# Reordering the passage between a quantized matrix product and a 3-bit linear layer, with x added in halves

**Profile.** One profiled execution on the slowest core, in us unless ns is written; L12 is line 12 of the kernel. 1 busy time (PEld: TensorE's weight loads), 2 busy tenths in 40 slices (PEclk: granted clock), 3 DMA queues, 4 the chain that ended last, 5 costly groups with the idle time before them and its releaser, 6 DMA issues.

```text
span 990.6 us, 11783 instructions
## 1 busy us (share of the span) xinstructions
PE 936.6 (95%) x4856; PEld 435.8 (44%) x4856; DVE 515.7 (52%) x938; ACT 246.4 (25%) x166; POOL 123.1 (12%) x130
## 2 busy tenths in 40 slices
PE   0798999999886999999999999999999999999998
PEld 0354454444333444444444444444444444444443
DVE  5778845548664989673753515435153351531111
ACT  4787674433442222221111001011010110100000
POOL 0000000033200000005222331130311302000000
PEclk9999999999987999999999999999999999999999
DMA  8898867699647631135877846464454654423210
GB/s 316 299 318 302 293 203 237 216 397 367 219 90 146 172 103 42 44 89 209 229 210 187 224 169 159 133 191 112 168 147 140 167 142 146 106 50 77 64 42 32
DMA packets 129112, 172.27 MB, mean 174 GB/s; under 512 B 76080, under 2 KB 78128, under 8 KB 122288
## 3 DMA queue, kind: packets, MB, share of 16 engines
q1 hardware_dynamic: 41136, 85.74, 27.6%
q10 hardware_dynamic: 81216, 52.43, 20.2%
q0 software_dynamic: 6720, 33.56, 9.4%
HBM read 104.60 MB, written 50.33 MB: 156 GB/s over the span
## 4 chain that ended last, share of the span: by engine, by line
PE 74%; DMA 8%; DVE 7%; issue 5%; ACT 4%; POOL 2%; SPq 0%; ACTq 0%; DVEq 0%; POOLq 0%
PE acc L1083 21%; PE acc L1084 21%; PE acc L1082 21%; PE acc L1049 9%; DMA rows<-in_x 3%; POOL W L368 2%; DVE bn_x L636 1%; ACT full L420 1%; ACT full L428 1%; DMA scratch<-in_L_ffn_weight_norm 1%; DMA W<-x_scratch 1%; DMA yT<-in_ctx 1%; DMA W<-in_x 1%; DMA scratch<-in_L_ffn_bias 1%; DVE W L776 1%
## 5 line engine op out<-in xcount | busy, mean ns | idle before, releaser
L1082 PE MATMUL acc<-W,yT 128*128 128x512 f16 x1024 | 388.1, 379 | 0.0
L1083 PE MATMUL acc<-W,yT 128*128 128x512 f16 x1024 | 388.1, 379 | 0.0
L1084 PE MATMUL acc<-W,yT 128*128 128x512 f16 x1024 | 388.1, 379 | 0.0
L1049 PE MATMUL acc<-W 128*128 128x512 f16 x1024 | 233.7, 386 | 1.4 <-DVE resid L690 1.3
L954 DVE SCALAR_TENSOR_TENSOR resid<-acc,drv,resid 128x512 f32<-128x512 f32 x64 | 48.1, 751 | 306.7 <-PE acc L1084 305.9
L1049 PEld LDWEIGHTS acc<-W 128*128 128x128 f16 x1024 | 99.4, 99 | 123.3 <-issue 10.7
L1084 PEld LDWEIGHTS acc<-W,yT 128*128 128x128 f16 x1024 | 100.2, 98 | 120.8
L1082 PEld LDWEIGHTS acc<-W,yT 128*128 128x128 f16 x1024 | 100.2, 98 | 120.6
L1083 PEld LDWEIGHTS acc<-W,yT 128*128 128x128 f16 x1024 | 100.2, 98 | 120.6
L420 ACT ACTIVATE full<-yT,par,drv 128x2048 int16<-128x2048 f32 x32 | 66.8, 2088 | 16.6 <-DMA yT<-in_ctx 14.7
L488 ACT ACTIVATE rows<-full,small 128x2048 f16<-128x2048 f32 x6 | 23.2, 3865 | 188.9 <-DMA yT<-rows 139.4
(11 more groups left out here) (131 smaller groups left out, 583.0 us busy)
## 6 DMA issues: line engine op xcount, KB each, us to landing
yT<-in_ctx ACTq DMA_DIRECT2D x26, 1024.0 KB, 7.6
x_scratch<-resid SPq DMA_DIRECT2D x64, 256.0 KB, 5.3
resid<-x_scratch SPq DMA_DIRECT2D x64, 256.0 KB, 4.0
out<-resid SPq DMA_DIRECT2D x64, 256.0 KB, 2.5
W<-in_x SPq DMA_DIRECT2D x8, 1024.0 KB, 9.4
W<-in_x ACTq DMA_DIRECT2D x8, 1024.0 KB, 7.5
yT<-in_ctx SPq DMA_DIRECT2D x6, 1024.0 KB, 13.4
full<-x_scratch SPq DMA_DIRECT2D x6, 1024.0 KB, 7.4
```

What stands on the lines that cost most here:

```text
L1049: last = nc.tensor.matmul(acc[i][:, :], u1T_rows(s // NC, r, None)[:, t * P:(t + 1) * P], u2[:, s % 2, t, :], start=(t == 0), stop=(t == T ...
L1082: nc.tensor.matmul(acc[bank][:, :], yh, wh, start=(t == 0), stop=False)
L1083: nc.tensor.matmul(acc[bank][:, :], yh, wl, start=False, stop=False)
L1084: last = nc.tensor.matmul(acc[bank][:, :], yl, wh, start=False, stop=(t == T - 1))
```

**Old kernel.**

| what | value |
|---|---|
| median of 3 runs (lowest to highest) | 995.01 us (993.72 to 995.49) |
| the profiled execution: time, span | 992.53 us, 990.6 us |
| TensorE matmul busy | 936.6 us (95%) |
| VectorE, ScalarE, GpSimd busy | 515.7 us, 246.4 us, 123.1 us |
| TensorE busy, granted clock, 270 to 280 us | 5.59 of 10 us, 0.66 |
| TensorE busy, granted clock, 300 to 310 us | 4.89 of 10 us, 0.52 |
| TensorE busy, granted clock, 320 to 330 us | 10.00 of 10 us, 1.00 |

**Reference program.**

```python
x = x + xattn(layernorm(x), ctx)      # x: 2 x 1024 x 2048, ctx: 2 x 2048 x 2048
x = x + ffn(layernorm(x))
# xattn: both operands are rounded to 8 bits (clip(round(v / s + z), 0, 255) - z) * s, then matmul
# ffn:   weights unpacked from 3-bit codes, w = (q / 7) * 2n - n in groups of 32, then x @ w.T + bias
```

**Modification.** The read-backs begin one pair of tiles sooner, behind the last store of the first batch's last step but without a wait for that step's stores. x comes in halves of a row into two buffers and is added in pieces of 512 columns. The packed bytes of the second weight chunk are loaded behind the last store of step 13 instead of the first store of step 14. ScalarE rounds the last context quarter ahead of the first row's high part. VectorE's residuals of the rows (`take_y`) and the load's conversion (`weights_in`) stand at other places between the evictions of the last shift. From the fourth shift on, TensorE spreads the column term behind the first tile instead of the second, and transposes of x in the second and third shift stand behind tiles 0 and 2 instead of 0 and 1.

```diff
 # SyncE
-                        sp.wait_ge(stored[n], 16 * RT)
+                        sp.wait_ge(stored[n], 16 * (RT - 1))
...
-                    if i % 2 == 1 and h in (2 * NC, 2 * NC + 1):
-                        load_y0(2 * (h - 2 * NC) + i // 2)
-                    if i == 0 and h == H1 - 2:
+                    if i % 2 == 1 and 2 * NC - 1 <= h <= 2 * NC + 1 and 0 <= 2 * (h - 2 * NC) + i // 2 + 1 < I:
+                        load_y0(2 * (h - 2 * NC) + i // 2 + 1)
+                    if i == I - 1 and h == H1 - 3:
                         load_weights(1)
 # GpSimd
+            def load_half(q):
+                i, a = q // 2, q % 2
+                if q >= 2:
+                    pool.wait_ge(x_added, 2 * (q - 1))
+                pool.dma_start(x_half[:, a], x_rows[i * P:(i + 1) * P, a * D // 2:(a + 1) * D // 2]).then_inc(half_loaded[a], 16)
+
+            pool.wait_ge(u1T_done, 2 * NT)
+            load_half(0)
+            load_half(1)
             for i in range(I):
-                if i == 0:
-                    pool.wait_ge(u1T_done, 2 * NT)
-                pool.dma_start(x_row, x_rows[i * P:(i + 1) * P, :]).then_inc(x0_loaded, 16)
                 pool.wait_ge(y0_loaded[i], 16)
-                pool.wait_ge(x0_loaded, 16 * (i + 1))
-                pool.tensor_tensor(y0_in[:, i], y0_in[:, i], x_row, ALU.add).then_inc(x_added, 1)
-                pool.wait_ge(x_added, i + 1)
+                for c in range(NC):
+                    a, k = c // 2, c % 2
+                    pool.wait_ge(half_loaded[a], 16 * (i + 1))
+                    part = y0_in[:, i, c * N:(c + 1) * N]
+                    pool.tensor_tensor(part, part, x_half[:, a, k * N:(k + 1) * N], ALU.add).then_inc(x_added, 1)
+                    if k == 1 and i + 1 < I:
+                        load_half(2 * i + a + 2)
+                pool.wait_ge(x_added, NC * (i + 1))
                 save_x1(i, y0_in[:, i])
 # ScalarE
+                    ctx_step(1)
                     if s == B * NC - 2 and j == 1:
                         y_high(0, 0)
-                    ctx_step(1)
 # VectorE
                         take_ctx(h + 2, 1, s + 1, j * 2 + 1)
-                        if s == B * NC - 2 and j == 1:
-                            take_y(0, 0)
                         finish_x1(h, 2, s)
...
-                        for i in range(I):
-                            if (j, i) == (0, 0):
-                                take_y(0, 1)
-                            finish_x1(h, i, s)
-                            if (j, i) == (0, 1):
-                                weights_in(1)
-                            if (j, i) == (0, 3):
-                                take_y(0, 2)
+                        if j == 0:
+                            take_y(0, 0)
+                            finish_x1(h, 0, s)
+                            finish_x1(h, 1, s)
+                            take_y(0, 1)
+                            finish_x1(h, 2, s)
+                            weights_in(1)
+                            finish_x1(h, 3, s)
+                        else:
+                            finish_x1(h, 0, s)
+                            finish_x1(h, 1, s)
+                            take_y(0, 2)
+                            finish_x1(h, 2, s)
+                            finish_x1(h, 3, s)
 # TensorE
-                if (j, i) == (0, 1):
+                if (j, i) == (0, 1 if s < WPREP else 0):
                     spread_columns(s)
...
-                        if s in (1, 2) and i < 2:
-                            transpose_x(h + 2, i)
+                        if s in (1, 2) and i % 2 == 0:
+                            transpose_x(h + 2, i // 2)
```

More of the change, by code:

```diff
@@ L104, in build @@
         bias_0 = wtmp[:, 0:N]
-        x_row = rows[:, :].rearrange("p a n -> p (a n)").bitcast(fp32)
+        x_half = rows[:, :].bitcast(fp32)
         x_piece = [scratch[:, 4 * N:5 * N], norms_2[:, :].rearrange("p o n -> p (o n)")]
@@ L182, in build @@
         spread_ready = sem("spread_ready")
-        x0_loaded = sem("x0_loaded")
+        half_loaded = [sem(f"half_loaded{j}") for j in range(2)]
         piece_loaded = [sem(f"piece_loaded{j}") for j in range(2)]
@@ L374, in load_piece @@
                 if q >= 2:
-                    pool.wait_ge(x_added, I + q - 1)
+                    pool.wait_ge(x_added, I * NC + q - 1)
                 pool.dma_start(x_piece[q % 2], x_rows[y * P:(y + 1) * P, c * N:(c + 1) * N]).then_inc(piece_loaded[q % 2], 16)
@@ L390, in _ @@
                         load_piece(q + 2)
-                pool.wait_ge(x_added, I + (y - I + 1) * NC)
+                pool.wait_ge(x_added, (y + 1) * NC)
                 save_x1(y, y_row)
@@ L714, in y_stats @@
             def y_stats(g, i):
-                dve.wait_ge(x_added, I + (g * I + i - I + 1) * NC)
+                dve.wait_ge(x_added, (g * I + i + 1) * NC)
                 y_partial(y_in[i % 2], i, True)
@@ L907, in step @@
                         for i in y_tiles:
-                            dve.wait_ge(x_added, i + 1)
+                            dve.wait_ge(x_added, (i + 1) * NC)
                             y_partial(y0_in[:, i], i, i == I - 1)
```

**Predicted.** TensorE was taken to bound the kernel, busy 95% of the span. Savings of 5.31 + 1.81 + 1.32 + 7.12 = 15.6 us, against about 1.5 us of new waits, gave 14 us net: 981 us, between 976.5 and 989.

**After the run.** The kernel now needs 2.2% less time.

The kernel with the change takes 972.59 us (971.72 to 973.67, 4 runs) against 994.37 us (993.16 to 995.49, 4 runs): a ratio of 0.9782, 95% interval 0.9765 to 0.9799, or 21.8 us less. The profiled execution after has 973.67 us and a span of 971.6 us.

A forecast was written before the change was run, and what follows sets the result against it.

The forecast's parts named there:

- the wait of 7.12 us: TensorE waiting for the second weight chunk's norms, loaded late; asking for the packed bytes earlier was to remove all 7.12 us.
- three waits of TensorE (5.31, 1.32 and 7.12 us): Passage to stage 2: waits for the last context quarter, an eviction behind row 1's residual, and second-chunk norms; all to go.
- The sum of what goes: Expected total saving on TensorE's path in the passage: 5.31 + 1.81 + 1.32 + 7.12 = 15.6 us.
- 1.81 us for 32 slow products behind the first wait: TensorE's slow restart after waiting for the last context quarter: 32 products take 8.88 us against 7.07 later; 1.81 us to go.
- the wait of 5.31 us: TensorE waiting for the last context quarter; rounding it before the first half-precision row and adding x earlier were to remove it.
- New waits in the passage: About 1.5 us set against the gain: shift spread one tile sooner, ScalarE and VectorE perhaps not ready.
- The strongest other side: DMA rings fill, quarters land late in three shifts, TensorE waits about 6 us in each, clock drops: 999 us; slower 0.08.
- Together they cover the 5.31 us: Quarter rounded before the row (up to 3.86 us) plus earlier x (3.36 us) remove TensorE's wait for the last context quarter.
- Four tiles or some 14 us earlier: Packed bytes asked for after the previous step's last tile: some 14 us earlier, more than the 7.12 us wait for norms.

**Why the prediction was wrong in size.**

The change takes 21.8 us off 994.37 us (972.59 us after), and its main cause is the last shift of stage 1 (the last of its eight parts of 512 columns), ahead of the second stage: it takes 30.61 us instead of 45.64. There VectorE made the rows' low parts (1.35 + 3.60 us each) ahead of evictions; the evictions, the store behind them, the load of the packed weights behind that store and its conversion came late, TensorE stood still, and when it went on it ran slowly. With the load moved alone that shift took 35.06 us and the kernel 984.44; with VectorE's new order alone 35.01 us and 986.58. In that shift either cut of the one chain is worth 10.6 us alone, and they overlap.

VectorE and TensorE in the last shift, before the change (a low part, the evictions behind it, and slow transposes and products behind the wait of 7.12 us):

```profile
289.56 3.60 DVE L726 TENSOR_TENSOR full<-W,full 128x2048 f16<-128x2048 f32 x1
293.08 1.40 DVE L690 SCALAR_TENSOR_TENSOR resid<-acc,drv,misc 128x512 f32<-128x512 f32 x2
...
306.19 1.06 PE L1033 MATMUL tpA<-ident_h,scratch 128*128 128x128 f16 x8 [0.49 <-DVE scratch L750]
308.75 11.46 PE L1049 MATMUL acc<-W 128*128 128x512 f16 x48
```

After it, the evictions ahead of the low part and the same transposes:

```profile
278.77 1.41 DVE L701 SCALAR_TENSOR_TENSOR resid<-acc,drv,misc 128x512 f32<-128x512 f32 x2
281.46 3.61 DVE L737 TENSOR_TENSOR full<-W,full 128x2048 f16<-128x2048 f32 x1
...
289.70 0.61 PE L1048 MATMUL tpA<-ident_h,scratch 128*128 128x128 f16 x8
```

- **Direction and main place: right.** The forecast was 14 us less, from three waits of TensorE (5.31, 1.32 and 7.12 us) that would go; all three went. Nothing behind swallowed the gain: stage 2 takes 670.55 us before and 670.20 after.
- **The sum of what goes was too small; this is the step that failed.** It was put at 15.6 us: the waits and 1.81 us for 32 slow products behind the first wait. The last two shifts gave up 20.7 us (less 1.5 of a new wait: 4.12 + 15.03 measured). In the last shift 9.3 us were waits and 5.8 us slow clock: 0.85 in the column sums (1.83 us to the next work instead of 0.98), 2.11 in the 32 products and the spread behind them (9.24 instead of 7.13), 1.86 in the 28 weight transposes (4.13 instead of 1.78, less 0.49 of waiting) and 0.94 in 48 products (11.30 instead of 10.36). The forecast had only the second of these, at 1.81 us. Of the 5.8 us, 2.96 ran behind the wait of 5.31 us and 2.80 behind that of 7.12. So the waits, put at 13.75 us, measured 14.9, and the slow clock, put at 1.81, measured 5.8. The row of the wait of 7.12 us showed the pause but not what followed it; the granted clock of 0.52 from 300 to 310 us, which stood on the page, did. After the change it is 1.00 from 260 to 310 us.
- **A part of the change was left out of the sum.** The transposes of x in the second and third shift stand behind tiles 0 and 2, so ScalarE has time to copy the first pair out. Two waits of 1.78 us went, some 0.9 + 1.6 us of others came; that stretch takes 98.49 us instead of 100.93, and 100.38 with the old places put back. That is about 2 us for a term that the forecast put at nothing.
- **New waits in the passage: 1.5 us forecast, 3.7 measured,** 2.2 for a late context quarter and 1.5 for the column term, which is spread a tile sooner. The wait for the spread (1.34 to 1.35 us) stands in every kernel that ran with the sooner spread; whether that place gains anything elsewhere no run shows. The wait for the quarter is not shown to be the change's: with only the load moved, in a program that is the same up to there, TensorE waited 1.17 us for that quarter, and in the kernel before not at all. The strongest other side had such late quarters in three shifts with a fall of the clock; in the passage it came in one, and the clock stayed at 1.00.
- **"Together they cover the 5.31 us" was too careful.** The quarter rounded ahead of the row, and the x added earlier, were taken to be both needed. With either of them put back, the shift before the last kept its 30.45 us (34.57 before the change), so beside the rest of the change either is enough; VectorE's new order alone left the wait at 5.33 us. With the rounding back behind the row it was close: the quarter was ready at 272.19 us, and TensorE came to it at 272.30. That kernel took 983.45 us, since it lost 6.7 us in stage 2.
- **"Four tiles or some 14 us earlier"** was the step on the load. It went out at 272.14 us instead of 294.20, 22 us earlier. The place itself is worth less than forecast: with the load at its old place in the changed kernel it went out at 280.80 us, 8.7 us later, and the last shift took 34.48 us. The other 13.4 us came with the rest of the change, 10.7 of them within the last shift, where the store ahead of the load no longer waits for VectorE's low parts. The load also became faster: its norms landed 3.7 us after their issue instead of 9.3. In the three kernels with the old place, where a transpose by DMA was in flight, they took 8.3 to 9.4 us, in the five with the early place 3.6 to 3.8; that the transpose is the reason is read from the order in time and not shown by a run.

The profiled executions differ by 18.9 us (992.53 and 973.67), not by 21.8: the one before lies 1.84 us below the median of its kernel, the one after 1.08 above. The causes above carry the 18.9; the rest is scatter between executions.

**What to carry to other kernels.**

A pause of TensorE can cost more than its length: price it by the granted clock of the stretch behind it, up to the point where an operation takes its usual time again. When a load is late, follow its queue back to what the instruction ahead of it waits for: here the load and the eviction order were one chain, either cut gave 10.6 us in a shift where the whole change gave 15.0, and the gains must not be added. And read every hunk of a reordering, small ones in an earlier stretch too, against the waits of that stretch.

**What the runs showed of the hardware.**

- **The slow clock behind a pause adds to its price, and the length of the pause alone does not tell how much.** In the kernel before, 2.96 us of slow work followed the wait of 5.31 us, and 2.80 us the wait of 7.12. Behind these waits sixteen column sums took 1.90 us instead of 1.05, and eight transposes 1.06 instead of 0.61; the granted clock of the stretches around them is 0.66 and 0.52, a mix of the two levels, 2.4 and 1.2 GHz. The Trainium skill, page "TensorE: Matmul & The Clock Gate", section "What's actually happening", has a gate that halves the clock after idling. The trace agrees. Behind the waits of 2.13 and 1.35 us after the change it shows no fall. Yet with the load at its old place in the changed kernel two waits of 0.96 and 0.95 us were followed by one (eight transposes in 1.05 us, granted clock 0.78), and with VectorE's new order alone two of 1.03 and 0.95 us by none (0.66 and 0.61 us, granted clock 1.00); what made the difference is not shown.
- **A transpose by DMA holds its issuing queue.** Its issue kept ScalarE's queue for 4.8 to 9.6 us in these traces, and ScalarE's own work behind it waited: with the last context quarter rounded behind the row again, the next operation began 0.1 us after the end of an issue of 9.62 us.
- **GpSimd's addition can block VectorE.** With x in whole rows a rounding that takes 0.75 us alone took 4.03 while an addition of 4.51 us ran:

```profile
232.14 4.51 POOL L368 TENSOR_TENSOR W<-W,rows 128x2048 f32<-128x2048 f32 x1 [12.78 <-DMA rows<-in_x]
```

```profile
233.17 4.03 DVE L670 TENSOR_SCALAR W<-full,drv 128x2048 f16<-128x2048 int16 x1 [5.04 <-ACT full L420]
```

The Trainium skill, page "SBUF — State Buffer", section "SBUF: two separate sides", calls the port pair of the two an exclusive lock: of a GpSimd instruction and a VectorE instruction that needs the pair, whichever starts first keeps it for its whole length. The trace agrees: the rounding ends 0.55 us after the addition. Not every VectorE instruction waits: an eviction that began 0.26 us into such an addition in the kernel before took its usual 0.75 us. In pieces of 512 columns two additions follow each other closely, and the longest such rounding in the profiled execution after the change is still 2.82 us.
